# Linear attention by feature: unpadded heads, and masked scores that move past the values in column strips

**Profile.** The page is one execution under the profiler, slowest core; times in us unless marked ns, Lnnn a source line. Parts: engine busy times, 40 slices in busy tenths (PEclk is TensorE's granted clock), DMA queues, the critical chain, the costliest instruction groups (busy, mean ns, idle before and its releaser), DMA issues.

```text
span 2516.9 us, 38340 instructions
## 1 busy us (share of the span) xinstructions
PE 2307.5 (92%) x14192; PEld 2016.4 (80%) x14192; DVE 1688.0 (67%) x3987; ACT 1226.0 (49%) x2324; POOL 413.0 (16%) x310
## 2 busy tenths in 40 slices
PE   4999978969999999999999999999999979999995
PEld 4988867858788788788788788788788758999995
DVE  4443357777767767767767767767777864567665
ACT  3111123346555555555555555555555552566663
POOL 3000012220001001001001000000000005466763
PEclk7777669979999999999999999999999988999998
DMA  6000000010000000000000000000000012355554
GB/s 205 1 0 0 0 10 15 14 34 1 1 1 17 1 1 18 1 1 17 1 1 18 1 1 18 1 8 10 1 1 1 1 35 100 112 184 185 192 190 163
DMA packets 70286, 98.28 MB, mean 39 GB/s; under 512 B 6652, under 2 KB 60927, under 8 KB 70144
## 3 DMA queue, kind: packets, MB, share of 16 engines
q1 hardware_dynamic: 66400, 87.96, 10.9%
q0 software_dynamic: 3744, 8.43, 0.9%
HBM read 79.77 MB, written 18.43 MB: 39 GB/s over the span
## 4 chain that ended last, share of the span: by engine, by line
PE 69%; DVE 14%; issue 7%; DMA 4%; POOL 2%; ACT 2%; SPq 1%; DVEq 0%; ACTq 0%; POOLq 0%
PE bank L1850 56%; PE bank L2234 6%; DVE x L1470 4%; PE bank L1974 3%; DVE pT_lo L1441 3%; DMA raw_gu<-in_gu_dram 1%; DVE zT_lo L1448 1%; POOL egu_lo L833 1%; PE bank L1955 1%; PE bank L1981 1%; POOL parts L842 1%; DVE prob L1421 1%; DMA parts<-ys,xg 1%; DVE QT_lo L1395 1%; SPq L554 1%
## 5 line engine op out<-in xcount | busy, mean ns | idle before, releaser
L1803 ACT ACTIVATE pT_hi<-bank 128x512 fp32r<-128x512 f32 (+3 forms) x640 | 326.6, 533 | 413.9 <-PE bank L2234 413.7
L1441 DVE TENSOR_TENSOR pT_lo<-bank,pT_hi 128x512 fp32r<-128x512 f32 (+3 forms) x640 | 378.3, 608 | 116.9 <-ACT pT_hi L1803 103.4
L1775 ACT ACTIVATE prob<-prob,nmax 128x1024 f32<-128x1024 f32 (+7 forms) x384 | 343.1, 895 | 77.9 <-DVE nmax L1429 77.6
L1421 DVE TENSOR_SCALAR_CACHE_REDUCE prob<-bank 128x512 f32<-128x512 f32 (+2 forms) x576 | 322.5, 595 | 1.5 <-PE bank L1850 1.5
L2234 PE MATMUL bank<-ident,prob 128*128 128x128 f32 x2176 | 320.7, 272 | 0.0
L2234 PEld LDWEIGHTS bank<-ident,prob 128*128 128x128 f32 x2176 | 264.9, 140 | 54.5
L1850 PE MATMUL bank<-pT_hi,V_hi 128*128 128x512 f32 (+3 forms) x640 | 261.7, 409 | 36.3 <-DVE pT_lo L1441 36.1
L1850 PE MATMUL bank<-KT_hi,QT_hi 128*128 128x512 f32 (+3 forms) x640 | 261.6, 409 | 26.8 <-DVE prob L1421 24.9
L1850 PE MATMUL bank<-KT_hi,QT_lo 128*128 128x512 f32 (+3 forms) x640 | 235.2, 367 | 0.0
L1850 PE MATMUL bank<-KT_lo,QT_hi 128*128 128x512 f32 (+3 forms) x640 | 234.7, 367 | 0.0
L1850 PE MATMUL bank<-pT_hi,V_lo 128*128 128x512 f32 (+3 forms) x640 | 234.6, 367 | 0.0
(11 more groups left out here) (328 smaller groups left out, 5515.8 us busy)
## 6 DMA issues: line engine op xcount, KB each, us to landing
raw_gu<-in_gu_dram SPq DMA_DIRECT2D x48, 704.0 KB, 4.2
raw_dn<-in_down_dram SPq DMA_DIRECT2D x24, 640.0 KB, 4.3
rows<-blank SPq DMA_DIRECT2D x1, 5934.0 KB, 30.9
xg<-rows SPq DMA_DIRECT2D x23, 258.0 KB, 2.8
part<-parts SPq DMA_DIRECT2D x8, 512.0 KB, 7.0
wmod<-in_wmod_dram SPq DMA_DIRECT2D x2, 1536.0 KB, 9.7
x<-in_x_dram SPq DMA_DIRECT2D x4, 512.0 KB, 8.9
wkq<-in_w_k_dram SPq DMA_DIRECT2D x16, 128.0 KB, 2.2
```

The source lines that it names most:

```text
L1421: ins = dve.tensor_scalar(p[:, at0 + c * CH:at0 + c * CH + n], b[:, 0:n], 1.0, LOWEST, ALU.mult, ALU.max, accum_out=p[:, at0 + width + c:a ...
L1441: dve.tensor_tensor(pT_lo[:, s, r0:CH], bank[S_RING + s][:, r0:CH], pT_hi[:, s, r0:CH].bitcast(F32), ALU.subtract).then_inc(s_plo, 1)
L1775: return act.activation(p, p, ACT.Exp, bias=nmax[:, q, r:r + 1], accum_out=rsum[:, half, q, r:r + 1])
L1803: act.activation(pT_hi[:, s, r0:CH], bank[S_RING + s][:, r0:CH], ACT.Copy).then_inc(s_phi, 1)
```

**Old kernel.**

| what | before |
|---|---|
| runs, median (lowest to highest), us | 2512.49 (2494.74 to 2513.11) |
| profiled execution: time / span, us | 2518.75 / 2516.9 |
| TensorE matmul busy over the span | 2307.5 us, 92% |
| VectorE busy | 1688.0 us, 67% |
| ScalarE busy | 1226.0 us, 49% |
| GpSimd busy | 413.0 us, 16% |
| chain that ended last: TensorE / VectorE | 69% / 14% |
| mean granted TensorE clock | 0.936 |

**Reference program.**

```python
def _L0_attn_ref(x, slope_rate, W_qkvu, W_out):
    q, k, v, u = jnp.split(x @ W_qkvu.T, 4, axis=-1)
    q = _silu(to_heads(q)); k = _silu(to_heads(k)); v = to_heads(v)
    def step(kv, inp):
        qi, ki, vi = inp
        qkv_none_diag = jnp.einsum('bhmd,bhde->bhme', qi * q_decay, kv)
        qk = jnp.einsum('bhmd,bhsd->bhms', qi, ki) * diag_decay
        qkv_diag = jnp.einsum('bhms,bhse->bhme', qk, vi)
        kv_new = block_decay * kv + jnp.einsum('bhsd,bhse->bhde', ki * k_decay, vi)
        return kv_new, qkv_none_diag + qkv_diag
    ...
    o = o * jax.lax.rsqrt(jnp.mean(o * o, axis=-1, keepdims=True) + EPS)
    return (u * o) @ W_out.T

mod = (_silu(L0_c) @ L0_wmod).reshape(L0_c.shape[0], 6, 1, -1)
h = _layernorm(x, axis=-1) * (1 + ca) + sa
x = x + ga * _L0_attn_ref(h, L0_attn_slope_rate, L0_attn_W_qkvu, L0_attn_W_out)
```

**Patch.** Query, key and u features are now made without padding in blocks of 128 features by 512 tokens. Two heads share a strip of 32 rows; the keys stand in two copies, one with the odd heads zeroed and one with the even heads zeroed. The masked scores are the moving operand: the values, widened with zeros to 32 columns a head, are stationary, and four strips write four groups of 32 output partitions, so that the output comes out with features on partitions and is not transposed. The mean square is a product of the squared output with a column of ones. The chunk loop is written out; the projections of the next chunk are placed between the tiles of this one, and the output products run one chunk late. One of two score buffers and the values take the place of the modulation weights, and the statistics of layer norm 1 for the first 12 tiles move into the stage. The diff, cut to its core:

```diff
-        wqk_hi = sb("wqk_hi", [P, KB, 2 * G0, P], F32R, where=st)
-        wqk_lo = sb("wqk_lo", [P, KB, 2 * G0, P], F32R, where=st)
+        wqk_hi = sb("wqk_hi", [P, KB, 2 * D], F32R, where=st)
+        wqk_lo = sb("wqk_lo", [P, KB, 2 * D], F32R, where=st)
...
+        qT = sb("qT", [P, 2, G0, CH], where=st)
+        kT = [sb(f"kT{n}", [P, 2, G0, CH], where=st) for n in range(2)]
+        qdT = sb("qdT", [P, 2, G0, CH], where=st)
...
+        AM = H0 * P
+        amat = [sb("amat", [P, HG, 2 * G0, P], where=st)[:, :, :, :],
+                by_wmod[:, 0:AM].rearrange("p (r j m) -> p r j m", r=HG, j=2 * G0)]
+        vt = by_wmod[:, AM:AM + 4 * D].rearrange("p (a n) -> p a n", a=2)
...
+            pool.wait_ge(mod_step, 10)
+            pool.memset(vt, 0.0).then_inc(a_sel, 1)
             pool.wait_ge(a_exp, H0)
             pool.affine_select(out=decay[:, :, :, :].rearrange("p r g m -> p (r g) m"),
                                in_=decay[:, :, :, :].rearrange("p r g m -> p (r g) m"),
                                compare_op=ALU.is_ge, fill=0.0, base=0,
...
+                def masked(T):
+
+                    for r in range(HG):
+                        dve.wait_ge(a_score, T * HG + r + 1)
+                        dve.tensor_tensor(amat[T % 2][:, r, :, :], bank[SIDE + r][:, :].rearrange("p (g m) -> p g m", m=P),
+                                          decay[:, r, :, :], ALU.mult).then_inc(a_mask, 1)
...
+                decayed_queries(0)
+                masked(0)
+                for T in range(2):
+                    decayed_keys(T)
+                for T in range(NT):
+                    c, t = T // TC, T % TC
+                    if T + 1 < NT:
+                        masked(T + 1)
+                    gated(T)
+                    next_state(T)
+                    if T + 2 < NT:
+                        decayed_keys(T + 2)
+                    out_lo(T)
+                    if t == G0 - 1 and c + 1 < NC_:
+                        decayed_queries(c + 1)
+                    if c:
+                        if t == 0:
+                            inverse(c - 1)
+                        added(T - TC)
+                        dve.wait_ge(a_add, T - TC + 1)
+                        statistics(1, [T - TC])
+                inverse(NC_ - 1)
+                for T in range(NT - TC, NT):
+                    added(T)
+                dve.wait_ge(a_add, NT)
+                dve.memset(spare[:, :], 0.0).then_inc(x_done[0], XD[0])
...
-                norm(1)
+                norm(1, NT - TC)
...
+                    if what == "q":
+                        wait(act, a_qd, (c - 1) * G0)
+                        wait(act, a_score, (c - 1) * TC * HG)
+                        act.activation(qT[:, c % 2, g, :], src, ACT.Silu).then_inc(a_evict, 1)
+                    elif what == "k":
+                        wait(act, a_score, (c - 1) * TC * HG)
+                        act.activation(kT[0][:, c % 2, g, :], src, ACT.Silu, scale=odd[:, 0:1])
+                        act.activation(kT[1][:, c % 2, g, :], src, ACT.Silu, scale=odd[:, 1:2]).then_inc(a_evict, 1)
+                    else:
+                        wait(act, a_gate, (c - 1) * TC)
+                        act.activation(uT[:, c % 2, g, :], src, ACT.Copy).then_inc(a_evict, 1)
+
+                def by_token(T):
+
+                    n = EVICTED["by", T, 0]
+                    b = bank[(n - 1) % 2]
+                    act.wait_ge(a_proj, n)
+                    wait(act, a_kd, T - 1)
+                    act.activation(ksil[:, T % 2, :], b[:, 0:D], ACT.Silu).then_inc(a_ks, 1)
+                    wait(act, a_kvn, T - 1)
+                    act.activation(vt[:, T % 2, :].rearrange("p (j s d) -> p j s d", s=4, d=D0)[:, :, 0::3, :],
+                                   b[:, D:2 * D].rearrange("p (j s d) -> p j s d", s=2, d=D0), ACT.Copy).then_inc(a_evict, 1)
+
...
+                    for what, c, g in steps:
+                        n = EVICTED[what, c, g]
+                        b = bank[(n - 1) % 2]
+                        wait(pe, a_evict, n - 2)
+                        for k in range(KB):
+                            if what == "by":
+                                ins = three(b[:, :], [a[:, k, c * P:(c + 1) * P] for a in h],
+                                            [w[:, k, 0:2 * D] for w in (wkvu_hi, wkvu_lo)], k == 0, k == KB - 1)
+                            else:
+                                weights = (wkvu_hi, wkvu_lo) if what == "u" else (wqk_hi, wqk_lo)
+                                m = {"q": 0, "k": D, "u": 2 * D}[what] + g * P
+                                ins = three(b[:, :], [w[:, k, m:m + P] for w in weights],
+                                            [a[:, k, c * CH:(c + 1) * CH] for a in h], k == 0, k == KB - 1)
+                        ins.then_inc(a_proj, 1)
...
+                def scores(T):
+
+                    c, cut = T // TC, slice(T % TC * P, (T % TC + 1) * P)
+                    pe.wait_ge(a_evict, EVICTED["k", c, G0 - 1])
+                    wait(pe, a_mask, T * HG)
+                    for j in range(2 * G0):
+                        for r in range(HG):
+                            s = slice(r * STRIP, (r + 1) * STRIP)
+                            ins = pe.matmul(bank[SIDE + r][:, j * P:(j + 1) * P], kT[j % 2][s, c % 2, j // 2, cut], qT[s, c % 2, j // 2, cut],
+                                            start=j == 0, stop=True, skip_group_check=True)
+                            if j == 2 * G0 - 1:
+                                ins.then_inc(a_score, 1)
+
+                def mixed(T):
+
+                    c, cut, b = T // TC, slice(T % TC * P, (T % TC + 1) * P), bank[2]
+                    wait(pe, a_gate, T)
+                    pe.wait_ge(a_qd, (c + 1) * G0)
+                    pe.wait_ge(a_kv, T * G0 + G0)
                     for g in range(G0):
+                        pe.matmul(b[:, g * P:(g + 1) * P], kv[:, g, :], qdT[:, c % 2, g, cut],
+                                  start=g == 0, stop=False, skip_group_check=True)
+                    pe.wait_ge(a_evict, EVICTED["by", T, 0])
+                    pe.wait_ge(a_mask, T * HG + HG)
+                    for j in range(2 * G0):
+                        for r in range(HG):
+                            at = head_of(r, j) * STRIP
+                            ins = pe.matmul(b[r * STRIP:(r + 1) * STRIP, j // 2 * P:(j // 2 + 1) * P], vt[:, T % 2, at:at + STRIP], amat[T % 2][:, r, j, :],
+                                            start=False, stop=j % 2 == 1, skip_group_check=True)
+                    ins.then_inc(a_o, 1)
+
...
-                        for g in range(G0):
-                            for r in range(HG):
-                                h = g * HG + r
-                                ins = pe.matmul(b[:, h * D0:(h + 1) * D0], amat[:, r, g, :], vt[:, t % 2, h * D0:(h + 1) * D0],
-                                                start=False, stop=True, skip_group_check=True)
...
+                def outer(T):
+
+                    b = side_bank(T, max(0, T // TC - (T % TC == 0)), max(0, T - TC))
+                    pe.wait_ge(a_kd, T + 1)
+                    v = vt[:, T % 2, :].rearrange("p (g j s d) -> p g j s d", g=G0, s=4, d=D0)
+                    for g in range(G0):
+                        ins = pe.matmul(b[:, g * P:(g + 1) * P].rearrange("p (j s d) -> p j s d", s=2, d=D0), kd[:, T % 2, g * P:(g + 1) * P], v[:, g, :, 0::3, :],
+                                        start=g == 0, stop=True, skip_group_check=True)
+                    ins.then_inc(a_kvn, 1)
+
+                def sums(c):
+
+                    b = side_bank(min(NT, (c + 1) * TC + 1), c, c * TC)
+                    pe.wait_ge(a_sq, (c + 1) * TC)
                     for t in range(TC):
                         for g in range(G0):
+                            ins = pe.matmul(b[:, t:t + 1], osq[:, (c * TC + t) % (2 * TC), g * P:(g + 1) * P], one[:, :],
+                                            start=t + g == 0, stop=g == G0 - 1, skip_group_check=True)
+                    ins.then_inc(a_ssq, 1)
+
+                def turned_out(T, states):
+
+                    c, b = T // TC, out_bank(T)
+                    if T < NT - TC:
+                        side_bank(states, c + 1, T)
+                    elif T == NT - 1:
+                        pe.wait_ge(a_std, NC_)
+                    pe.wait_ge(a_olo, T + 1)
+                    for k in range(KB):
+                        ins = three(b[:, 0:D], [o[:, T % (2 * TC), k * P:(k + 1) * P] for o in (oT_hi, oT_lo)],
+                                    [w[:, k, :] for w in (wo0_hi, wo0_lo)], k == 0, k == KB - 1)
+                    ins.then_inc(a_out, 1)
+
+                project(FIRST[:-1])
+                scores(0)
+                project(FIRST[-1:])
+                for T in range(NT):
+                    if T + 1 < NT:
+                        scores(T + 1)
+                    mixed(T)
```

(188 more changed lines are left out.)

194 lines of the change are left out of this document (29 added, 165 removed).

**Forecast.** TensorE was taken to bound layer 0's linear attention, in a serial row of stages. Products of 136 us, plus 10 for ends and stalls and 15 for lower clock, gave about 160 against 271 us: kernel 2400 us, from 2370 to 2440.

**Outcome.** Change in run time: -5.2%.

The changed kernel takes 2375.8 us, the median of four runs (2373.98 to 2376.94); the kernel before, run beside it, 2503.61 us (2494.19 to 2513.11). The ratio is 0.9483, 95% interval 0.9447 to 0.952. The profiled execution of before, at 2518.75 us, is longer than every timed run of its kernel here (2487.92 to 2513.55 us), so the two traces lie further apart (142 us) than the medians do (128 us).

What follows compares the result with a forecast made beforehand.

Steps and rivals of the forecast that it cites:

- TensorE bounds the stage: Layer 0's linear attention, about 70 to 341 us: TensorE limits its 271 us, and any saving comes off the kernel's total.
- The list of what is removed: Same stage: 48 of 192 query and key products, 96 u products for 48, 32 output transposes, masked-score weight loads go.
- Products of 136 us at the full clock: TensorE's work in layer 0's linear attention after the change, summed from product starts at the full clock: 136 us.
- the 512-column products: Term of the 136 us: 240 products of 512 columns at 0.23 us each, 55 us.
- the scores: Term of the 136 us: score products in linear attention, 16 x 1.17 us, 19 us.
- past values: Term of the 136 us: 512 past-value passes at an estimated 0.05 us, if column strips run side by side, 26 us.
- state, outer products and sums: Term of the 136 us: state products, outer products and column sums in linear attention, 25 us.
- output products: Term of the 136 us: the output products of linear attention, 11 us.
- An allowance of 10 us for ends and stalls and of 15 us for stretches at the lower clock: Added to the 136 us of TensorE products in linear attention, making the stage about 160 us.
- VectorE needs near 100 us and does not take over: In linear attention: masking 64 x 0.684 us, 44 us, plus some 55 more; masking is issued one tile ahead.
- The strongest way to slower: Linear attention's clock stays 0.50, the 136 us double, projection banks stall 20 us: stage about 290, kernel 2532 us; slower 0.02.
- If only the strips do not overlap: Past-value products in linear attention: column strips fail to run side by side, costing 40 us more, kernel 2440 us.

**Why the prediction was right.**

The main cause is the past-value product. The kernel before made the masked scores the stationary operand, loaded a block of 128 by 128 for every pass, and moved 16 columns past it. With this orientation alone put back, the changed kernel took 2442.98 us against 2375.8: 67 us of a gain of 119 to 128 (the kernel before took 2494.8 to 2503.61 us, by occasion). It costs in two ways.

- The passes. 512 of them cover 79.0 us of the stage before and 16.5 after. At the full clock a pass took 117 ns with a 128-column block of weights, 77 ns with 32-column blocks, all of a strip one after another, and 34 ns with the four strips in turn. The gain is the overlap of strips: within one strip a pass with a 32-column block still starts only every 109 ns, but four strips run at once (strip after strip, only neighbours do in part).
- The clock. With 128 columns moved past the old stationary blocks, and nothing else changed, the kernel before took 45 us less (2449.76 against 2494.8 us), although the passes had eight times as many columns to move. Its output then mixes eight heads, so this is a trial of the time and not a kernel to use. Its stage took 219 us at a granted clock of 0.97, against 284 us at 0.69 in the trace of before, which is of an execution 24 us longer than that median. All that shares the stage pays for the lower clock: scores, projections and output products of the same number take 24 us less after the change.

From that trial to the changed kernel it is another 74.0 us, of which the traces show 73.0 in the stage. By the distances between starts, past values are 46.1 us less there, query and key products 21.6, and outer and state products 11.0; all else together is 5.7 more.

The steps of the prediction, in their order:

- TensorE bounds the stage, and what it gives back comes off the total: right, 138 us off the stage and 2.9 us off its start, of 142.4 us between the spans. The stage was taken to last 271 us from about 70 us; its first product starts at 61.08 us, so 284 us was there to be cut in that trace. The list of what is removed says 48 of 192 query and key products; 96 go, and the sum, with 240 products of 512 columns left, already has it so.
- Products of 136 us at the full clock: measured were 136.5 us by starts, which hold some time at the lower clock, so about 130 at the full one. Its terms: the 512-column products 60 against 55; the scores 19.3 against 19; past values 16.5 against 26; state, outer products and sums 26.1 against 25; output products 14.8 against 11. The estimate of 50 ns a pass for the column strips was too high, since 34 ns were measured; it was offset by the other terms, which were too low by 10 us together and hold the lower clock; that the sum came out within 1 us is in part luck.
- An allowance of 10 us for ends and stalls and of 15 us for stretches at the lower clock: the lower clock is the term that was most mis-sized. TensorE sat idle for 9.5 us, as said, but the clock was 0.95 over the stage, which is worth 146 x 0.05 = 7 us, and that is already in the 136.5. So 8 us too many stood here and 6 in the products; the stage took 146 us, not 160, and the kernel 2375.8 us, not 2400, near the low end of the range. Most of the rest of these 24 us is the start: the forecast was taken from 2512.49 us, and the kernel before took 2503.61 us beside the changed one.
- VectorE needs near 100 us and does not take over: right, it was busy for 93.9 of 146 us; TensorE waited on it for 4.7 us in all, by the list of waits of TensorE in that stretch (us in total, times, longest):

```profile
PE bank L1914 <- issue: 3.4, 3, 1.3
PE bank L1914 <- ACT qT L1607: 2.2, 1, 2.2
PE bank L1914 <- DVE kvn L1079: 2.0, 2, 1.3
PE bank L2005 <- DVE amat L1057: 1.1, 1, 1.1
PE bank L1914 <- DVE gates L946: 0.8, 1, 0.8
PE bank L2051 <- DVE x L1100: 0.8, 1, 0.8
```

- The strongest way to slower, a clock of 0.50 throughout: it did not come. The prediction saw the clock fall right behind the 16-column passes and set only 15 us for it after, without saying why it would stay up. Two trials with the old orientation, kept or put back, that moved 128 columns show why: the clock was 0.97 in the old order of the work and 0.94 in the new, so it goes with the 16 columns. That part of the forecast was right with its reason left out.
- If only the strips do not overlap, 40 us more: with the strips put one after another the kernel took 17.5 us more, but neighbouring strips still overlapped in part. At the 109 ns between starts within one strip, 512 passes without any overlap would take 56 us, 39 more than the 16.5 measured (an estimate); so the price was sound.

The unpadded heads, the other named part of the change, are worth less: with the query and key products made twice, as many as with padding, the kernel took 18.1 us more, and the 11.0 us of the outer and state products, whose passes fell from 128 to 64 each, were not undone. Writing the chunks out was not undone by itself either. TensorE's idle time did not fall with it (7.0 us before, 9.5 after). With the old orientation in the new order the clock was 0.79 against 0.69 in the trace of before; as that trace is a long one, whether the order has a part in the clock stays open.

The Trainium skill, page "TensorEngine Tiling (Array Packing)", section "Performance Considerations", gives this very move: where few columns move, swap the stationary and the moving operand and use column tiling, four tiles for 32 columns. The runs agree: 117 ns a pass became 34. Its page "TensorE: Matmul & The Clock Gate", section "What's actually happening", says that the half clock is the default state and activity releases it. The traces agree that both levels occur, 0.50 and 1.00, and add that matmul records covered 277 of the 284 us in the stage whose clock was 0.69.

**What to carry to other kernels.**

Where a product loads a full block of weights to move a few columns, price it twice: once by the passes, and once by the granted clock of the stretches behind it. A quick trial is to let more columns move past the same weights: if the kernel gets shorter, as here by 45 us, the clock was part of the cost. Then swap the operands, put the narrow one in column strips, and order the loop so that neighbours stand in different strips, which was worth 17.5 us here.

**What the runs showed of the hardware that was not expected.**

- More work was quicker: 128 in place of 16 moving columns in 512 passes took 45 us off the kernel before, as the granted clock of the stage went from 0.69 (in its longer trace) to 0.97. The added columns cost next to nothing: at the full clock 32 passes take 3.79 us with 128 columns and 3.70 us with 16, and 6.85 us with 16 in a run at the lower clock (0.50).
- The order of two loops is worth 17.5 us: the same 32 passes over four column strips take 1.08 us in turn and 2.46 us strip by strip, with weight loads of the same 110 ns each. Within one strip passes start 109 ns apart, against 112 ns with blocks of 128 columns: a narrower block of weights gains by the strips beside it and not by itself.
- Making u in 48 products of 512 columns and not in 96 of 256 saves nothing at the full clock: 96 starts took 11.8 us in the run of the kernel before with 128 moving columns, where the clock was 1.00 at all of them, and the 48 take 11.5 us.
